# Dilated attention with three stack buffers, and later keys zeroed by Pool after the exponential

**Trace summary.** One profiled execution on the slowest core, in us unless ns is written; L12 is line 12 of the kernel. 1 busy time (PEld: TensorE's weight loads), 2 busy tenths in 40 slices (PEclk: granted clock), 3 DMA queues, 4 the chain that ended last, 5 costly groups with the idle time before them and its releaser, 6 DMA issues. The chain is left out here.

```text
span 1796.4 us, 28703 instructions
## 1 busy us (share of the span) xinstructions
PE 1452.8 (81%) x9626; PEld 865.3 (48%) x9655; DVE 899.3 (50%) x2074; ACT 559.6 (31%) x1061; POOL 272.0 (15%) x236
## 2 busy tenths in 40 slices
PE   7597978689983079999964468998989959899997
PEld 4266656446553067878743341342434224444544
DVE  2455545133335545445457657675756043636353
ACT  2022322311123333333331320454545721212121
POOL 0000000000007723333046210000000010000000
PEclk9588989889995589999976675898989989999999
DMA  4914040020406735445133056123220040000000
GB/s 151 162 65 48 5 45 1 6 90 12 158 0 192 276 117 149 137 136 147 53 120 99 24 82 101 72 24 37 31 30 1 1 191 1 12 0 12 0 12 12
DMA packets 69648, 126.25 MB, mean 70 GB/s; under 512 B 8561, under 2 KB 52538, under 8 KB 68282
## 3 DMA queue, kind: packets, MB, share of 16 engines
q1 hardware_dynamic: 60730, 111.45, 24.9%
q0 software_dynamic: 3072, 8.39, 1.4%
q10 hardware_dynamic: 5760, 5.25, 0.8%
HBM read 86.72 MB, written 38.01 MB: 69 GB/s over the span
## 5 line engine op out<-in xcount | busy, mean ns | idle before, releaser
L2256 DVE CUSTOM_DVE_ANT_0 c_masked<-c_bank,c_masks 128x512 f32<-128x512 f32 x256 | 165.5, 689 | 74.6 <-PE c_bank L2132 74.0
L2232 ACT ACTIVATE c_probs<-c_score 128x512 f32<-128x512 f32 x256 | 145.6, 602 | 109.6 <-PE c_score L2161 102.7
L1395 PE MATMUL e_h<-e_xh,m_wh 128*128 128x128 f16 x640 | 129.1, 225 | 0.0
L1395 PE MATMUL e_h<-e_xl,m_wh 128*128 128x128 f16 x640 | 126.6, 221 | 0.0
L1395 PE MATMUL e_h<-e_xh,m_wl 128*128 128x128 f16 x640 | 126.4, 221 | 0.0
L2132 PE MATMUL c_bank<-c_ks,c_qs 65*128 65x512 f16 x256 | 113.0, 447 | 7.6 <-PEq L47 5.6
L2449 DVE CAST f_high<-f_hf 128x512 bf16<-128x512 f32 x96 | 44.4, 463 | 144.7 <-ACT f_hf L2430 143.6
L1447 ACT ACTIVATE e_hf<-e_h,e_b_in 128x128 f32<-128x128 f32 x320 | 91.3, 369 | 75.3 <-PE e_h L1395 75.2
L640 DVE TENSOR_REDUCE a_mx<-a_bank 128x4 f16<-128x512 f32 (+2 forms) x192 | 82.3, 466 | 60.3 <-PE a_bank L485 58.1
L2160 PE MATMUL c_score<-c_masks,ident 128*128 128x512 f16 x256 | 101.0, 395 | 10.6 <-DMA c_ks<-k_parts 9.9
L1406 PE MATMUL e_y<-m_wh,e_hh 128*128 x320 | 89.8, 280 | 19.7 <-issue 15.0
(11 more groups left out here) (368 smaller groups left out, 2976.7 us busy)
## 6 DMA issues: line engine op xcount, KB each, us to landing
g_raw<-in_moe_w SPq DMA_DIRECT2D x32, 512.0 KB, 4.8
e_raw<-in_ffn_w SPq DMA_DIRECT2D x32, 352.0 KB, 3.3
ffn_high<-e_raw_high SPq DMA_DIRECT2D x32, 176.0 KB, 1.9
ffn_low<-e_raw_low SPq DMA_DIRECT2D x32, 176.0 KB, 1.9
f_wl<-ffn_low SPq DMA_DIRECT2D x1, 5632.0 KB, 22.8
x_slots<-x_zeros SPq DMA_DIRECT2D x1, 5120.0 KB, 17.7
e_xt<-x_slots SPq DMA_DIRECT2D x40, 128.0 KB, 2.0
y_slots<-e_y ACTq DMA_DIRECT2D x40, 128.0 KB, 3.4
```

Source lines behind the costliest of these rows:

```text
L1395: last = pe.matmul(hb[half * GROUPS + g][:, n * P:(n + 1) * P], weights(ws, base + (c * HID + hc * P), P), xs[:, half, c * P:(c + 1) * P], ...
L2232: act.activation(probs[:, n % 2, h, :], score[p % SCORE_BANKS][:, :], ACT.Exp).then_inc(exp_done.sem, 1)
L2256: dve.tensor_tensor_reduce(masked[:, u % 2, :], banks[u % MAX_BANKS][:, :], mask_q[:, t, :], 1.0, MASKED, ALU.add, ALU.max, mx[:, t, h:h + ...
```

**Starting point.**

| what | us |
| --- | --- |
| median of 3 runs (lowest, highest) | 1807.14 (1805.42, 1807.44) |
| the profiled execution, its time | 1799.26 |
| the profiled execution, its span | 1796.4 |
| TensorE busy in the span | 1452.8 |
| VectorE busy | 899.3 |
| ScalarE busy | 559.6 |
| Pool busy | 272.0 |
| first exponential of batches 0, 1, 2, 3 starts at | 110.34, 166.66, 235.26, 303.77 |
| the last copy of the stage starts at | 354.33 |

**Computes.**

```python
scores = jnp.einsum('bhsid,bhsjd->bhsij', qg, kg)
scores = jnp.where(causal, scores, jnp.finfo(scores.dtype).min)
m = scores.max(-1, keepdims=True)
p = jnp.exp(scores - m)
s = p.sum(-1, keepdims=True)
o = jnp.einsum('bhsij,bhsjd->bhsid', p, vg) / s
lse = m[..., 0] + jnp.log(s[..., 0])
...
wts = jnp.exp(L - m)
y = (wts[..., None] * O).sum(0) / wts.sum(0)[..., None]
...
return y @ o_w + o_b
```

**Modification.** The projection also computes batch 0's values, stores them to device memory with a column of ones per head and reads them back in the order of the seven blocks; later batches do the same in the attention stage, from eight products on whole tokens. It also loads the stacks of batches 0 and 1 before it ends; batch 2's goes to a third buffer, half of it in the space of a tensor that is loaded later. The batches are written out one after the other as steps of one unit, with every task at a fixed step; batch i's closing work lies among the steps of batch i + 1. Scores go to three banks of one unit each and exponentials to six buffers. The mask product of the second pass is gone: Pool zeroes the exponentials of later keys in place, and TensorE weighs values four units behind the scores. The normalization of this sublayer is the variant with a shift that another stage had already, in which ScalarE applies it and Pool computes the shift. The diff is cut to its core.

```diff
-                pe.matmul(pair[p % 2][:, n, :, :], k["ident16"][:, :], k["causal_t"][:, :], start=True, stop=False,
-                          skip_group_check=True)
                 for m in range(4):
                     h = 4 * g + m
                     c = block_columns(j, h)
-                    last = pe.matmul(pair[p % 2][:, n, m, :], stacks.kk[half][0:ROWS, h, c],
-                                     stacks.q[half][0:ROWS, h, c], start=False, stop=True, skip_group_check=True)
+                    last = pe.matmul(bank[:, m * P:(m + 1) * P], stacks.kk[i % 3][0:ROWS, h, c], stacks.q[i % 3][0:ROWS, h, c],
+                                     start=True, stop=True, skip_group_check=True)
...
+            def past_only(s):
+
+                part = probs[:, s % PROBS, :, :]
+                pool.wait_ge(exp_done.sem, s + 1)
+                pool.affine_select(out=part, in_=part, compare_op=ALU.is_ge, fill=0.0, base=0, pattern=[[0, 4], [1, P]],
+                                   channel_multiplier=-1).then_inc(exp_kept.sem, 1)
...
+PROBS = 6
+WEIGH_LATER = 4
+SCORE_BANKS = 3
+UNITS = QUADS * BLOCKS
+MAX_STEPS = 22
...
+            for s in range(LAST_STEP + 1):
+                if s < B * UNITS:
+                    scores(s)
+                for n, (i, u) in enumerate(max_units(s)):
+                    if u == 0:
+                        stacks.wait_loaded(pe, i)
+                    maximum(i, u)
+                if 0 <= s - WEIGH_LATER < B * UNITS:
+                    weighted(s - WEIGH_LATER)
+                for i, g in each_task(TURN_U_AT, s):
+                    turn_u(i, g)
...
+            for half in (0, 2, 1):
+                stacks.set_edges(sp, k["edges"], half)
+            store(0)
+            sp.wait_ge(stored[0].sem, stored[0].at(0, 16 * 2 * NM))
+            stacks.load(sp, 0)
+            sp.wait_ge(ones_set, TILES)
+            sp.wait_ge(v_kept, TILES)
+            values.store(sp, 0)
+            store(1)
+            values.load(sp, 0)
+            sp.wait_ge(stored[1].sem, stored[1].at(0, 16 * 2 * NM))
+            stacks.load(sp, 1)
+            store(2)
+            store(3)
...
+        self.ve = [ctx.enter_context(nc.sbuf_tensor(f"a_ve{n}", [P, BLOCKS, H, 2 * DH], F32)) for n in range(2)]
+        self.wide = ctx.enter_context(nc.sbuf_tensor("a_v_wide", [P, TILES, H, 2 * DH], F32))
```

More of the change, by code:

```diff
@@ L182, in slot_columns @@
     return block_columns(s, 0) if s < 4 else (block_columns(4 + (s - 4) // 2, (s - 4) % 2) if s < 8 else block_columns(6, s - 8))
[L184 to L261, removed]
@@ L263, with __init__ @@
 class Stacks:
     LOADS = 16 * 2 * PARTS
[L269 to L272, removed]
+    def __init__(self, ctx, nc, tag, q_dram, k_dram, buffers):
+        self.tag, self.buffers, self.q, self.kk = tag, buffers, [], []
+        self.loaded = [Signal(ctx, nc, f"{tag}_stack_loaded{n}", self.LOADS) for n in range(buffers)]
+        self.edges = [ctx.semaphore(f"{tag}_stack_edges{n}") for n in range(buffers)]
@@ L286, in set_edges, with wait_edges, load @@
             src = edges[0:rows, :].unsqueeze(1).broadcast_to([rows, H, SEQ])
[L287 to L292, removed]
+            sp.dma_start(dst[ZERO_ROW:ZERO_ROW + rows, :, :], src).then_inc(self.edges[n], 16)
+    def wait_edges(self, eng, n):
+        eng.wait_ge(self.edges[n], self.EDGES)
+    def load(self, sp, i, n=None):
+        n = i % self.buffers if n is None else n
@@ L294, in load @@
         for part in range(PARTS):
             rows = slice(part * DH, (part + 1) * DH)
-            for dst, src, which in ((self.q[half], self.q_dram, part // 2), (self.kk[half], self.k_dram, part % 2)):
+            for dst, src, which in ((self.q[n], self.q_dram, part // 2), (self.kk[n], self.k_dram, part % 2)):
                 s = src[which].rearrange("(d h) t -> d h t", h=H)
-                sp.dma_start(dst[rows, :, :], s[:, :, batch_cols(i)]).then_inc(self.loaded[half].sem, 16)
-    def wait_loaded(self, eng, i, half):
-        eng.wait_ge(self.loaded[half].sem, (i - half) * (self.LOADS // 2) + self.LOADS)
+                sp.dma_start(dst[rows, :, :], s[:, :, batch_cols(i)]).then_inc(self.loaded[n].sem, 16)
@@ L303, with wait_loaded @@
+    def wait_loaded(self, eng, i, n=None):
+        if n is None:
+            n = i % self.buffers
+            eng.wait_ge(self.loaded[n].sem, (i // self.buffers + 1) * self.LOADS)
+        else:
+            eng.wait_ge(self.loaded[n].sem, (i - n) * (self.LOADS // 2) + self.LOADS)
 class Attend:
@@ new lines, with head_slot, __init__, store @@
+HEAD_ORDER = (0, 2, 1, 3)
+def head_slot(h):
+    return 4 * HEAD_ORDER.index(h % 4) + h // 4
+class Values:
+    LOADS = 16 * 9
+    def __init__(self, ctx, nc, dram):
+        self.dram = dram
+        self.ve = [ctx.enter_context(nc.sbuf_tensor(f"a_ve{n}", [P, BLOCKS, H, 2 * DH], F32)) for n in range(2)]
+        self.wide = ctx.enter_context(nc.sbuf_tensor("a_v_wide", [P, TILES, H, 2 * DH], F32))
+        self.stored = [ctx.semaphore(f"a_v_stored{n}") for n in range(B)]
+        self.loaded = [ctx.semaphore(f"a_v_loaded{n}") for n in range(B)]
+    def store(self, sp, i):
+        rows = self.dram[i * SEQ:(i + 1) * SEQ, :, :]
+        sp.dma_start(rows.rearrange("(t p) h d -> p t h d", p=P), self.wide[:, :, :, :]).then_inc(self.stored[i], 16)
+    def load(self, sp, i):
+        ve, done = self.ve[i % 2], self.loaded[i]
+        rows = self.dram[i * SEQ:(i + 1) * SEQ, :, :]
+        sp.wait_ge(self.stored[i], 16)
+        sp.dma_start(ve[:, 0:TILES, :, :], rows.rearrange("(j p) h d -> p j h d", p=P)).then_inc(done, 16)
+        for j in (4, 5):
+            for odd in range(2):
+                heads = slice(8 * odd, 8 * odd + 8)
+                src = rows[(j - 4) * 256:(j - 3) * 256, heads, :].rearrange("(p two) h d -> two p h d", two=2)[odd]
+                sp.dma_start(ve[:, j, heads, :], src).then_inc(done, 16)
+        for q in range(4):
+            heads = slice(head_slot(q), head_slot(q) + 4)
+            src = rows[:, heads, :].rearrange("(p four) h d -> four p h d", four=4)[q]
+            sp.dma_start(ve[:, 6, heads, :], src).then_inc(done, 16)
@@ new lines, with quad_step @@
+PROBS = 6
[3 more added lines that the diff above has]
+MAX_STEPS = 22
+def quad_step(g, later):
+    return BLOCKS * g + BLOCKS - 1 + WEIGH_LATER + later
+KEEP_AT = {quad_step(g, 1): g for g in range(QUADS)}
+TURN_U_AT = {quad_step(g, 2): g for g in range(QUADS)}
+DIVIDE_AT = {quad_step(g, 3): g for g in range(QUADS)}
+TURN_Y_AT = {quad_step(1, 6): 0, quad_step(3, 4): 1}
+KEEP_Y_AT = {quad_step(1, 7): 0, quad_step(3, 5): 1}
+OUT_AT = {quad_step(3, 6): 0, quad_step(3, 8): 1}
+ADD_AT = {quad_step(3, 7): 0, quad_step(3, 9): 1}
@@ new lines, with each_task @@
+BIAS_AT, SETTLE_AT = quad_step(1, 0), quad_step(3, 10)
+APPLY_AT = quad_step(3, 12)
+TURN_X_AT = {quad_step(3, 13): 0, quad_step(3, 15): 1}
+KEEP_X_AT = {quad_step(3, 14): 0, quad_step(3, 16): 1}
+FIRST_BRANCHES_AT, KEEP_FIRST_AT, LAST_BRANCH_AT = MAX_STEPS, MAX_STEPS + 1, MAX_STEPS + 2
+VALUES_AT = {19: 0, 21: 1}
+KEEP_VALUES_AT = {20: 0, 22: 1}
+LAST_STEP = (B - 1) * UNITS + max(KEEP_X_AT)
+def each_task(table, s):
+    for i in range(B):
+        if s - i * UNITS in table:
+            yield i, table[s - i * UNITS]
@@ new lines, in max_units, with dilated_attention, sb, sig @@
+def max_units(s):
+    i, u = s // UNITS + 1, s % UNITS
+    if i >= B or u >= MAX_STEPS:
+        return []
+    return [(i, n) for n in range(UNITS * u // MAX_STEPS, UNITS * (u + 1) // MAX_STEPS)]
+def dilated_attention(nc, k, w, stacks, values, wv, bv, wo, bo):
+    with Stage(nc) as ctx:
+        def sb(name, shape, dt=F32):
+            return ctx.enter_context(nc.sbuf_tensor(f"a_{name}", shape, dt))
+        def sig(name, per):
+            return Signal(ctx, nc, f"a_{name}", per)
+        def ps(name):
+            return ctx.enter_context(nc.psum_tensor(f"a_{name}", [P, SEQ], F32))
+        mx = sb("mx", [P, MAX_SLOTS, H], F16)
+        mrow = sb("mrow", [H, SEQ])
+        mt = sb("mt", [H, SEQ], F16)
+        probs = sb("probs", [P, PROBS, 4, P])
+        us = sb("us", [P, 2, SEQ])
+        recip = sb("recip", [P, 2, TILES, 4])
+        y = sb("y", [P, TILES, D])
+        yT = sb("yT", [P, KD, SEQ])
+        max_bank = [ps(f"max{n}") for n in range(2)]
+        score = [ps(f"score{n}") for n in range(SCORE_BANKS)]
+        u_bank = [ps(f"u{n}") for n in range(2)]
+        misc = ps("misc")
+        norm = Settled(ctx, nc, k, "a")
+        s_done, s_max = sig("s_done", UNITS), sig("s_max", UNITS)
+        m_turned, m_first, m_best = sig("m_turned", 2), sig("m_first", 1), sig("m_best", 2)
+        m_row = [sig(f"m_row{n}", 16) for n in range(2)]
+        t_done, exp_done, exp_read = sig("t_done", UNITS), sig("exp_done", UNITS), sig("exp_read", UNITS)
+        u_kept, u_turned, recip_ready, y_kept = (sig(n, QUADS) for n in ("u_kept", "u_turned", "recip_ready", "y_kept"))
+        y_turned, yT_kept = sig("y_turned", KD), sig("yT_kept", KD)
```

(199 more changed lines are left out.)

390 lines of the change are left out of this document (168 added, 222 removed).

**Forecast.** TensorE was taken to bound each dilated attention batch. The terms, -60 for the batches, -11 for the last and +12 for the later start, sum to -59 us; with a few kept back, 1752 us was predicted, range 1732 to 1778.

**After the run.** New time over old: 1.0091, so slower.

The changed kernel takes 1819.11 us (1800.51 to 1824.64, 20 runs) against 1800.88 us (1796.61 to 1810.01, 20 runs) of the kernel before, timed with it: a ratio of 1.0091, 95% interval 1.0075 to 1.0107. It is slower by about 0.9%. The profiled execution has a span of 1815.3 us, against 1796.4 before.

What follows compares the result with a forecast made beforehand.

Steps and rivals of the forecast that it cites:

- A repeating batch of 69 us becomes about 45, the first of 57 also about 45: Dilated attention: removing TensorE idle time, mask products and most value products saves 12 + 24 + 24 = 60 us.
- A mask product was counted at 9 us for 28: Attention units: dropping 28 mask products per batch, 0.40 us each with overlap, saves 9 us, not 11.
- The value products were counted as 48 against 8: End of each batch: 48 products with a gathered operand against 8 on whole tokens, saving some 7 of 13 us.
- The idle time of 8 us between batches goes with the third buffer: Before a batch TensorE waits for its stack; filling the third buffer earlier removes 8 us in two batches.
- The last batch gains 11 us: Last attention batch: six exponential buffers instead of two gain some 11 us; its closing 13 us stay.
- A start 12 us later: Before the first score: added transfers cost 22 us, less the first values product of 10 us; net +12.
- Pool's select costs 0.64 us and stays hidden: Attention: 28 selects take 18 us per batch on Pool, hidden because they run four units ahead of their reader.
- The feared way to a slower kernel: Pool's in-place fp32 select takes 2.5 us, pacing every unit at 70 us per batch, near 1870 us; slower 0.04.

**Why the prediction was wrong.**

The forecast was 1752 us (1732 to 1778); 1819.11 us were measured, slower than the kernel before by 0.9%. The forecast started from 1807.14 us, the median of three runs; over 20 runs the kernel before took 1800.88.

**Main cause.** TensorE did more than half of its work in the changed stage at its lower clock. Batch 0 shows it best: from its first exponential, at 125 us, to 178.5 us TensorE worked without a gap, at a mean granted clock of 0.57, and needed 53.5 us for what the kernel before did in 41.0, at a clock of 1.00, with 95 matmuls more. Of the stretches of 1 us in which it worked in this stage, 148 of 256 stood at 1.2 GHz, against 53 of 257 before. That the clock is the cause was shown from the other side: with unused fp32 products ahead of each batch's first score, 6 in batch 0 and 16 in the others, and nothing else altered, the same matmuls of batch 0 took 34.2 us and the kernel 1790.36 us, a ratio of 0.9942 where the changed kernel has 1.0091.

Idle stretches ahead of a batch are not what is new: before, they were 8.2, 8.1 and 3.5 us long, now 7.7, 6.5 and 7.3, and the clock fell in each of them, or 1.3 us after the shortest. New is that it stays down: before, it rose 5, 5 and 8 us after the work began again, now 28, 16 and 15 us after it. Two things in the change bear on that. The mask product left the units: with that product alone put back the clock rose 5 us into batch 0 instead of 47 and 19, 8 and 11 us into the others, and the kernel took 1812.35 us in spite of 112 products more. And the block of fp32 value products (10.4 us), which before stood right ahead of batch 0's first score and during which the clock rose (at 101 us), moved into the projection; that its loss matters is argued from the unused fp32 products, which did its part in the same place, and was not tried with the block itself.

**Second cause.** The row of maxima, a small transfer that every score of a batch waits for, was issued behind the nine transfers that reload the values: ready at 180.70 us, issued at 186.30, landed at 190.6. TensorE waited 24.4 us for these rows in four batches. With the row issued first the wait was 3.5 us, 6.5 us of waiting for the values were new, and the kernel took 1798.97 us (0.9985). With both, the row first and a few unused fp32 products ahead of each batch, it took 1767.44 us (0.9815): the two causes make 52 of the 67 us between the forecast and the changed kernel.

Point by point:

- *A repeating batch of 69 us becomes about 45, the first of 57 also about 45.* This is the step that failed. It subtracted idle time, mask products and value products from a batch that ran at a clock of 0.98, as if the clock were a property of the stage. The batches took 66.3, 67.1 and 62.2 us. With the row first and the clock held up by unused products they took 40.8, 50.7 and 50.1: then the subtraction was about right, 5 us too good for the repeating ones. Two of its terms were too large. A mask product was counted at 9 us for 28, from its duration of 0.40 us; at the upper clock it set the next product back by 0.22 us, which makes an estimated 6.2 us. The value products were counted as 48 against 8, but 48 are matmuls of the trace and 8 are products of the program, 16 matmuls; they took 9.15 us per batch before and about 4 us after at the upper clock, so that some 5 us go and not 7.
- *The idle time of 8 us between batches goes with the third buffer.* The wait for the stack did go; the wait for the row of maxima took its place, since the work that had covered it (the value products) had been moved away.
- *The last batch gains 11 us, since TensorE waits a quarter of its time on two exponential buffers.* It gained none: 34.3 us from first to last exponential before, 38.4 after, and 38.8 with the row first and the clock held up. The wait was misread: of the 9.5 us that TensorE idled from 303 to 343 us, the trace before puts 0.5 us down to the exponentials, and most to the closing work of the batch before and to copies of what had been weighed. After the change TensorE idles only 2.9 of 39 us there, but the closing work of batch 2 now lies among the units, and the clock is 0.73 where it was 0.91. Of the 38.8 us some 17 still ran at half clock. What the rest is worth was not tried.
- *A start 12 us later.* Right, and by its own terms: the maxima began 23.7 us later (22 were forecast), the values product ahead of the first score was gone, and the first exponential came 14.7 us later. The added transfers kept the maxima waiting until 91.2 us where they had begun at 67.5. With the loads of batch 0's values and batch 1's stack issued later, the maxima started at 66.4 us, but then the first row of maxima landed 16.7 us after its issue, behind them; the first exponential came 10 us sooner and the kernel took 1815.67 us.
- *Pool's select costs 0.64 us and stays hidden.* Right: 634 ns, 70.8 us in all, and 0.4 us of waiting for it. The feared way to a slower kernel, a select of 2.5 us, for which no row gave that price, did not come about; the kernel became slower in a way that the prediction did not name at all.

The Trainium skill, "TensorE: Matmul & The Clock Gate", Part 1, says of the clock that "the default state is throttled, and activity releases the throttle". The trace agrees in part: the clock fell with every idle stretch between batches (3.5 to 8.2 us), but in batch 0 TensorE was never without a matmul for 47 us before the clock rose, where in the kernel before some 5 us of work with the mask product in it came before the rise.

**What to carry to other kernels.**

Before subtracting work from a TensorE-bound stage, find in the trace what stands ahead of each rise of the clock there and whether the change takes that away: read the granted clock in stretches of 1 us, with the matmuls ahead of each rise. A product that looks like pure cost may bring the clock up, and work that looks like a tail may be covering a transfer's latency. Before counting a wait as won, read what ended it. In a queue whose order the program fixes, try the small transfer that an engine waits for ahead of a bulk reload, and look at what the reload then holds up.

**What the runs showed of the hardware that was not expected.**

- Work without gaps can stay at 1.2 GHz. 426 matmuls, most of them with 65 or 66 rows in fp16 or with 32 columns of weights in fp32, kept TensorE busy for 53.5 of 53.5 us at a mean clock of 0.57; with 12 fp32 matmuls with full 128 x 128 weights (5.4 us) ahead of them, the same matmuls ran at 1.00 in 34.2 us. Once up, the clock held through such work, for 147 us in the kernel with the row first and a few fp32 products ahead of each batch. It fell during idle stretches of 6.5 to 8.2 us, and with the row issued first also within 0.6 us of stalls of 1.6 and 2.0 us. What exactly raises it is not shown: in batch 2 of the changed kernel it rose after 15 us of such work by itself.
- A transfer of 16 KB lands the later, the more lies ahead of it: 2.1 us from issue to landing with no bulk load in front, 4.3 us behind the reload of the values, 16.7 us behind the loads of the stacks, the values and x. The Trainium skill, "DMA: Bandwidth & Descriptors", section on queues, rings and completion order, says that descriptors on an engine are consumed in ring order; these three durations agree with that.
